# Routed layers: second norm, feed-forward and put-back in two halves of two batch pairs

### Which function is being tuned?

```
def _L1_ffn_ref(x, attention_mask, position_ids, router_w, router_b, wq, wk, wv, wo, w1, w2, ln1, ln2):
    b, s, d = x.shape                                  # 8, 512, 256
    weights = (x @ router_w)[..., 0] + router_b[0]
    k = int(CAP * s)                                   # 64
    topv, topi = jax.lax.top_k(weights, k)
    sel_mask = (weights > topv[:, -1][:, None]).astype(x.dtype)
    sel_idx = jnp.sort(topi[:, :k - 1], axis=1)
    x_sel, w_sel = x[bidx, sel_idx], weights[bidx, sel_idx]
    hn = rmsnorm(x_sel, ln1)
    ...
    a = jax.nn.softmax(sc, axis=-1)                    # 16 heads
    o = jnp.einsum('bhqk,bhkd->bhqd', a, v).transpose(0, 2, 1, 3).reshape(b, kc, d) @ wo
    x1 = x_sel + o
    x2 = x1 + jax.nn.gelu(rmsnorm(x1, ln2) @ w1) @ w2  # 256 -> 1024 -> 256
    proc = x2 * w_sel[..., None]
    out = jnp.zeros_like(x).at[bidx, sel_idx].set(proc)
    return out + x * (1.0 - sel_mask)[..., None]

    x = x + 0.5 * _L0_ffn_ref(_layernorm(x), ...)
    x = x + _L0_attn_ref(_layernorm(x), ...)
    x = x + 0.5 * _L0_ffn_ref(_layernorm(x), ...)
    x = x + 0.5 * _L1_ffn_ref(_layernorm(x), ...)      # routed layer, first time
    x = x + _L1_attn_ref(_layernorm(x), ...)
    x = x + 0.5 * _L1_ffn_ref(_layernorm(x), ...)      # routed layer, second time
```

### What does the change do?

The second norm, the turning, the up and down matmuls, GELU and the put-back are split into two halves of two pairs. The first half's norm follows the addition of pair 1 on VectorE, its turning stands ahead of turn_p of pair 3, and its up and down matmuls stand between the last pieces of pairs 2 and 3. The second half follows. Three sequences are put back among the second half's matmuls and five after them. Up matmuls have 256 columns in place of 512, twice as many; the passing rows are added sequence by sequence between the other pieces. The banks are assigned anew, and the two pairs of a half share one bank for the down results, so VectorE reads them when both are done.

```diff
+        HALF = PAIRS // 2
+        HALF_COLS = HALF * P
         RMS_STEPS = 2 * PAIRS + 1 + RSQRT_STEPS + PAIRS
-
-        def rms_square(dve, call, pr, src):
-            at = call * RMS_STEPS + 2 * pr
+        HALF_STEPS = 2 * HALF + 1 + RSQRT_STEPS + HALF
+
+        def half_at(a):
+
+            return RMS_STEPS + a * HALF_STEPS
...
-        def rms_scale(dve, call, src, gain):
+        def rms_scale(dve, at, lo, hi, src, gain):
+            c = [col[:, i, lo:hi] for i in range(3)]
             dve.wait_ge(rms_step, at)
-            dve.tensor_scalar(col[:, 0, :], col[:, 0, :], 1.0 / D, RMS_EPS, ALU.mult, ALU.add).then_inc(rms_step, 1)
-            rsqrt_newton(dve, rms_step, at + 1, col[:, 0, :], col[:, 1, :], col[:, 2, :])
+            dve.tensor_scalar(c[0], c[0], 1.0 / D, RMS_EPS, ALU.mult, ALU.add).then_inc(rms_step, 1)
...
-        PUT_BANK = (2, 4, 6, 0)
+        H_BANK, UP_BANK, DOWN_BANK = (3, 2), ((4, 5, 3), (0, 1, 2)), (6, 7)
+        PUT_BANK = (3, 5, 3, 5, 0, 3, 5, 0)
+        PUT_FREE = (0, 0, 1, 2, 0, 3, 4, 5)
+
+        def up_slot(a, f):
+
+            return ps[:, UP_BANK[a][f % 3], 0:HALF_COLS]
...
+        def turn_half(pe, a):
+            pe.wait_ge(rms_step, half_at(a + 1))
+            if a == 0:
+                pe.wait_ge(s_step, 6 * (PAIRS - 1) + 4)
+            for k in range(KD):
+                for i in range(HALF):
+                    at = k * HALF_COLS + i * P
+                    last = pe.transpose(ps[:, H_BANK[a], at:at + P], h[:, HALF * a + i, k * P:(k + 1) * P], ident[:, :])
+            last.then_inc(h_turned, 1)
+
+        def up(pe, a, part):
+            pe.wait_ge(h_out, KD + KD * (a + 1))
+            for f in range(4 * part, 4 * part + 4):
+                if f >= 3:
+                    pe.wait_ge(gel_out, FFN // P * a + f - 2)
+                for k in range(KD):
+                    last = pe.matmul(up_slot(a, f), w1[:, k, f * P:(f + 1) * P], h_t[:, k, half_cols(a)],
+                                     start=(k == 0), stop=(k == KD - 1))
+                last.then_inc(up_done, 1)
+
+        def down(pe, a, i):
+            for f in range(FFN // P):
+                if i == 0:
+                    pe.wait_ge(gel_out, FFN // P * a + f + 1)
+                pr = HALF * a + i
+                last = pe.matmul(ps[:, DOWN_BANK[a], i * D:(i + 1) * D], gel[:, f, pr * P:(pr + 1) * P],
+                                 w2[:, f, :], start=(f == 0), stop=(f == FFN // P - 1))
+            last.then_inc(down_done, 1)
+
+        def put(pe, b):
+            pr, i = b // 2, b % 2
+            pe.wait_ge(proc_step, 4 * max(pr + 1, HALF * (pr // HALF + 1) if i == 1 else 0))
+            if PUT_FREE[b] > 0:
+                pe.wait_ge(put_out, PUT_FREE[b])
+            rows = slice(i * ROWS, (i + 1) * ROWS)
+            for t in range(TILES):
+                out = ps[:, PUT_BANK[b] + t // 2, (t % 2) * D:(t % 2 + 1) * D]
+                pe.matmul(out, slot_hot[rows, pr, t, :], proc_hi[rows, pr, :], start=True, stop=False)
+                last = pe.matmul(out, slot_hot[rows, pr, t, :], proc_lo[rows, pr, :], start=False, stop=True)
+            last.then_inc(put_done, 1)
...
-                                  (turn_p, 2), (project, 1), (values, 2), (turn_p, 3), (turn_o, 2), (values, 3),
-                                  (project, 2), (turn_o, 3), (project, 3)):
+                                  (turn_p, 2), (project, 1), (values, 2), (turn_half, 0), (turn_p, 3), (turn_o, 2),
+                                  (values, 3)):
                     piece(pe, pr)
-                turn_h(1, 2 * RMS_STEPS)
-                pe.wait_ge(h_out, 4)
-                for f in range(FFN // P):
-                    if f >= 4:
-                        pe.wait_ge(gel_out, f - 3)
-                    for k in range(KD):
-                        last = pe.matmul(ps[:, 2 + f % 4, :], w1[:, k, f * P:(f + 1) * P], h_t[:, k, :],
-                                         start=(k == 0), stop=(k == KD - 1))
-                    last.then_inc(up_done, 1)
-                for pr in range(PAIRS):
-                    for f in range(FFN // P):
-                        if pr == 0:
-                            pe.wait_ge(gel_out, f + 1)
-                        last = pe.matmul(ps[:, (6, 7, 0, 1)[pr], 0:D], gel[:, f, pr * P:(pr + 1) * P],
-                                         w2[:, f, :], start=(f == 0), stop=(f == FFN // P - 1))
-                    last.then_inc(down_done, 1)
-                for b in range(BATCH):
-                    pr, i = b // 2, b % 2
-                    pe.wait_ge(proc_step, 4 * max(pr + 1, 2 if b == 2 else 0))
-                    if b == 3:
-                        pe.wait_ge(proc_step, 4 * PAIRS)
-                    if b >= 4:
-                        pe.wait_ge(put_out, b - 3)
-                    rows = slice(i * ROWS, (i + 1) * ROWS)
-                    for t in range(TILES):
-                        out = ps[:, PUT_BANK[b % 4] + t // 2, (t % 2) * D:(t % 2 + 1) * D]
-                        pe.matmul(out, slot_hot[rows, pr, t, :], proc_hi[rows, pr, :], start=True, stop=False)
-                        last = pe.matmul(out, slot_hot[rows, pr, t, :], proc_lo[rows, pr, :], start=False, stop=True)
-                    last.then_inc(put_done, 1)
+                up(pe, 0, 0)
+                project(pe, 2)
+                turn_o(pe, 3)
+                up(pe, 0, 1)
+                project(pe, 3)
+                down(pe, 0, 0)
+                down(pe, 0, 1)
+                turn_half(pe, 1)
+                up(pe, 1, 0)
+                up(pe, 1, 1)
+                put(pe, 0)
+                put(pe, 1)
+                down(pe, 1, 0)
+                put(pe, 2)
+                down(pe, 1, 1)
+                for b in range(3, BATCH):
+                    put(pe, b)
...
+                def scale_half(a):
+                    rms_scale(dve, half_at(a) + 2 * HALF, HALF * a, HALF * (a + 1), x1, ln2)
...
+                def processed(pr):
+                    dve.wait_ge(down_done, HALF * (pr // HALF + 1))
+                    dve.tensor_tensor(proc[:, pr, :], ps[:, DOWN_BANK[pr // HALF], (pr % HALF) * D:(pr % HALF + 1) * D],
+                                      x1[:, pr, :], ALU.add).then_inc(proc_step, 1)
...
+                softmax_shift(dve, 0)
+                softmax_shift(dve, 1)
+                divide(dve, 0)
+                softmax_shift(dve, 2)
+                divide(dve, 1)
+                add_and_square(0)
+                softmax_shift(dve, 3)
+                add_and_square(1)
+                scale_half(0)
+                divide(dve, 2)
+                pass_by(0)
+                divide(dve, 3)
+                add_and_square(2)
+                add_and_square(3)
+                scale_half(1)
+                for b in (1, 2, 3):
+                    pass_by(b)
+                processed(0)
+                processed(1)
+                put_back(0)
+                put_back(1)
+                pass_by(4)
+                pass_by(5)
+                put_back(2)
+                pass_by(6)
+                pass_by(7)
+                processed(2)
+                processed(3)
+                for b in range(3, BATCH):
+                    put_back(b)
...
+                def half_copy(a):
+                    act.wait_ge(h_turned, 2 + a)
+                    for k in range(KD):
+                        act.activation(h_t[:, k, half_cols(a)], ps[:, H_BANK[a], half_cols(k)],
+                                       ACT.Copy).then_inc(h_out, 1)
+
+                def gelu(a, part):
+                    for f in range(4 * part, 4 * part + 4):
+                        act.wait_ge(up_done, FFN // P * a + f + 1)
+                        act.activation(gel[:, f, half_cols(a)], up_slot(a, f), ACT.Gelu_apprx_tanh).then_inc(gel_out, 1)
...
-                                  (p_copy, 2), (exponential, 3), (p_copy, 3), (o_copy, 2), (o_copy, 3)):
+                                  (p_copy, 2), (exponential, 3), (half_copy, 0), (p_copy, 3), (o_copy, 2)):
                     piece(pr)
-                h_copy(1)
-                for f in range(FFN // P):
-                    act.wait_ge(up_done, f + 1)
-                    act.activation(gel[:, f, :], ps[:, 2 + f % 4, :], ACT.Gelu_apprx_tanh).then_inc(gel_out, 1)
+                gelu(0, 0)
+                o_copy(3)
+                gelu(0, 1)
+                half_copy(1)
+                gelu(1, 0)
+                gelu(1, 1)
```

More of the change, by code:

```diff
@@ L1188, in routed_layer, with rms_square @@
         put_out = sem("put_out")
+        HALF = PAIRS // 2
+        HALF_COLS = HALF * P
         RMS_STEPS = 2 * PAIRS + 1 + RSQRT_STEPS + PAIRS
-        def rms_square(dve, call, pr, src):
-            at = call * RMS_STEPS + 2 * pr
+        HALF_STEPS = 2 * HALF + 1 + RSQRT_STEPS + HALF
+        def half_at(a):
+            return RMS_STEPS + a * HALF_STEPS
+        def rms_square(dve, at, pr, src):
```

(46 more changed lines are left out.)

### What does the profiler show before the change?

The page is one execution under the profiler, slowest core; times in us unless marked ns, Lnnn a source line. Parts: engine busy times, 40 slices in busy tenths (PEclk is TensorE's granted clock), DMA queues, the critical chain, the costliest instruction groups (busy, mean ns, idle before and its releaser), DMA issues. The chain is left out here.

```text
span 2881.4 us, 39763 instructions
## 1 busy us (share of the span) xinstructions
PE 2485.0 (86%) x14369; PEld 1352.2 (47%) x14369; DVE 2123.2 (74%) x3942; ACT 1570.0 (54%) x2517; POOL 844.4 (29%) x816
## 2 busy tenths in 40 slices
PE   6999999989999999999999567688988888898376
PEld 3444444444444444444444355255655555565254
DVE  3479688878979886888715654489788879877754
ACT  5655454555555554545554341277667767767251
POOL 3444333434443443434444100002112112202200
PEclk9999999999999999999999666599999999999677
DMA  5000000000000000000000101000000000000101
GB/s 167 28 1 1 0 1 1 1 1 1 1 1 1 1 1 1 1 1 1 1 1 1 63 1 38 1 1 2 2 2 3 2 3 2 2 2 2 49 16 59
DMA packets 29189, 33.11 MB, mean 11 GB/s; under 512 B 6408, under 2 KB 25416, under 8 KB 28984
## 3 DMA queue, kind: packets, MB, share of 16 engines
q1 hardware_dynamic: 28008, 27.89, 3.1%
q0 software_dynamic: 976, 2.56, 0.3%
HBM read 25.59 MB, written 4.19 MB: 10 GB/s over the span
## 5 line engine op out<-in xcount | busy, mean ns | idle before, releaser
L760 POOL TENSOR_TENSOR g_lo<-g_full,g_hi 128x512 f16<-128x512 f32 x512 | 659.0, 1290 | 910.1 <-ACT g_hi L851 908.1
L851 ACT ACTIVATE g_full<-hid,b_col 128x512 f32<-128x512 f32 x512 | 351.7, 687 | 559.5 <-PE hid L152 558.1
L150 PE MATMUL hid<-y_hi,w_hi 128*128 128x512 f16 x1024 | 396.0, 387 | 37.6 <-DVE y_lo L837 34.9
L151 PE MATMUL hid<-y_lo,w_hi 128*128 128x512 f16 x1024 | 395.2, 386 | 0.0
L152 PE MATMUL hid<-y_hi,w_lo 128*128 128x512 f16 x1024 | 394.7, 385 | 0.0
L150 PE MATMUL acc<-g_hi,w_hi 128*128 128x512 f16 x1024 | 388.9, 380 | 0.0
L151 PE MATMUL acc<-g_lo,w_hi 128*128 128x512 f16 x1024 | 388.9, 380 | 0.0
L152 PE MATMUL acc<-g_hi,w_lo 128*128 128x512 f16 x1024 | 388.6, 379 | 0.0
L851 ACT ACTIVATE g_hi<-hid,b_col 128x512 f16<-128x512 f32 x512 | 349.0, 682 | 0.0
L2095 DVE TENSOR_REDUCE mla_m_col<-mla_ps 128x1 f32<-128x512 f32 (+3 forms) x512 | 225.0, 483 | 62.3 <-PE mla_ps L1937 56.5
L2220 ACT ACTIVATE mla_p_full<-mla_ps 128x1280 f32<-128x1280 f32 x128 | 158.4, 1237 | 139.5 <-PE mla_ps L1967 139.2
(11 more groups left out here) (370 smaller groups left out, 4837.7 us busy)
## 6 DMA issues: line engine op xcount, KB each, us to landing
stage<-in_L_ffn_w_dram SPq DMA_DIRECT2D x16, 512.0 KB, 4.9
x<-in_L_attn_x_dram SPq DMA_DIRECT2D x8, 512.0 KB, 8.1
routed_w<-in_L_ffn_w_dram SPq DMA_DIRECT2D x4, 1024.0 KB, 8.1
out_dram<-x SPq DMA_DIRECT2D x8, 512.0 KB, 4.5
mla_sums<-mla_sum_row SPq DMA_DIRECT2D x128, 2.0 KB
mla_wq<-in_L_attn_Wq_dram SPq DMA_DIRECT2D x1, 1024.0 KB, 7.0
mla_wout<-in_L_attn_Wout_dram SPq DMA_DIRECT2D x1, 1024.0 KB, 9.2
routed_wqkv<-in_L_ffn_wq_dram SPq DMA_DIRECT2D x2, 256.0 KB, 2.9
```

Of the source, the lines that this page charges most:

```text
L150: pe.matmul(out, w_hi, v_hi, start=first, stop=False)
L151: pe.matmul(out, w_hi, v_lo, start=False, stop=False)
L760: pool.tensor_tensor(g_lo[:, g, :], g_full[:, g, :], g_hi[:, g, :], ALU.subtract).then_inc(tail_done, 1)
L851: act.activation(out[:, g, :], hid[:, ht % 4, :], ACT.Gelu, bias=b1_col[:, ht:ht + 1], scale=1.0 / WS).then_inc(gelu_done, 1)
```

### How long did it take before?

| | |
|---|---|
| median of 3 runs | 2885.16 us (2885.03 to 2890.66) |
| profiled execution | 2883.19 us, its span 2881.4 us |
| TensorE busy in the span | 2485.0 us (86%) |
| VectorE, ScalarE busy | 2123.2 us (74%), 1570.0 us (54%) |
| mean granted TensorE clock | 0.931 of full speed |
| last attention piece to last put-back, first routed layer | 1709.39 to about 1759.3 us |
| the same, second routed layer | 2822.08 to about 2872.0 us |
| output DMAs | 8 of 512 KB, median 4.5 us from issue to landing |

### Did it help?

The edit saved 0.61% of the run time.

The changed kernel takes 2867.8 us (median of four, 2865.22 to 2869.53) against 2885.3 us before (also of four; a fourth run has joined the three of the table above). The ratio of the two is 0.9939, 95% interval 0.9927 to 0.9951: 0.6% faster, 17.5 us. The profiled executions, 2883.19 and 2869.53 us, lie 13.7 us apart: single executions of either kernel scatter by 4 to 7 us, the first of the two is faster than every other run of its kernel and the second the slowest of its four. The traces are compared with each other, the medians with medians. The experiments further down were timed beside 13 runs of the kernel before with a median of 2886.67 us (2883.34 to 2890.6), and their ratios are taken against these.

What follows compares the result with a forecast made beforehand. The prediction took a serial chain, not one busy engine, to bound the kernel where the change acts. Gains less givebacks were stated as about 8 us per layer, 16 for both, plus 1 us of drain: 17 us, so 2868 us, range 2861 to 2877.

Steps and rivals of the forecast that it cites:

- this wait: TensorE after the last attention piece: the 5.52 us wait for the norm of all four pairs is taken out.
- up matmuls that get faster: Up on TensorE: 64 halves of 256 columns come to the 14 us that 512-column matmuls take at the high clock.
- Three of eight additions moved off the end: VectorE's end: 3/8 of 9.14 us, 3.4 us, moves under the second half's down matmuls.
- passing rows that VectorE still adds when down ends: VectorE at the end of down: 1 us given back for passing rows still being added.
- TensorE's work as unchanged in amount: TensorE: its matmul work stays, a down matmul of 256 columns taking 0.22 us.
- The output drain gains 1 us: Last layer's output: with five instead of eight sequences left at the end, the drain keeps up better, 1 us more.
- About 2 us of other waits: Last attention pieces: some 2 us of waits besides the norm's are taken out.
- 1 us given back because the first norm stands before divide of pair 2: Attention of pair 2: the first norm standing before divide gives back about 1 us.
- The copy between the halves, 0.8 us: Between the two halves: 0.8 us given back for the copy.
- both pairs read only when the half is done, 1.5 us: End of a half: 1.5 us given back because both pairs are read only when it is done.
- The low clock costs 2 to 3 us in both layers together: First half's up among attention: 1.2 GHz could lose 14 us at most in both layers; 2 to 3 us expected.
- The strongest way to end slower: First half's up and down: low clock throughout, 28 us in both layers against 17 gained, 2896 us; slower by over 0.2%: 0.03.

### Why the prediction came out, and which of its steps did not

**The main cause.** Before the change TensorE waited 5.5 us in each routed layer for one norm over all four pairs, behind the last attention piece. With the first half normed during the attention and the second half during the first half's matmuls, that wait is gone. With one late norm put back, and the halves of the matmuls and the early put-back kept, the kernel took 2887.87 us, ratio to before 1.0001 (0.9991 to 1.001), against 2869.84 us for the same order with the early norm: the early norm, with the turning and copying that it lets run early, is worth 18 us, as much as the whole change gained (17.5). In the traces of these two kernels, the stretch from the last attention pieces to the last addition is 58.3 against 49.9 us in both layers. Of the 8.4 us that came back per layer, 5.8 were waiting, turning and copying ahead of the up matmuls, and 2.6 up matmuls at the low clock (1.2 GHz, half of full speed) behind the wait. The prediction put this wait first, and that step held. The same run shows that cutting the work in halves gains nothing by itself: its stretch is 2.3 us longer than the 56.0 us before the change.

**The forecast of 2868 us** was met by 2867.8, and that close a hit is luck. The prediction's layer terms, 5.5 + 2 + 3.4 gained and 1 + 0.8 + 1.5 + 1 given back, add up to 6.6 us and not to the 8 that it states; with 1 us for the output drain that is 14.2 us and 2871 us. The traces show 6.4 and 6.2 us a layer and 1.3 behind the last addition, so the sum of the listed terms was close, and the slip of 1.4 us a layer happened to match the 3.8 us by which the difference of the medians exceeds that of the traces. If the slip stands for up matmuls that get faster (15.6 us to 14 us), that did not happen: they took 17.0 us. And the terms partly cancel:

- *Three of eight additions moved off the end save 3.4 us a layer, less 1 us for passing rows that VectorE still adds when down ends.* The 1 us held: VectorE turned to the down results 1.0 us after they were ready. The saving failed. With the put-back all at the end again, the stretch from the last attention pieces to the last addition was 49.9 and 49.8 us in the two layers, against 49.5 and 49.8, and its part behind the first half, where the clock disturbs it least, 27.3 us against 26.7: 0.6 us at most in place of 2.4. The sum took TensorE's work as unchanged in amount but did not ask where it lies: the put matmuls of three sequences now stand inside the second half's down chain, which takes 9.8 us with them and 7.1 without. Work taken off the end of one engine was put into the path of another.
- *The output drain gains 1 us.* About right with the additions as they are: from the last addition to the end of the span 8.1 us in place of 9.4. But with the put-back all at the end it was 8.5, so only 0.4 of it belongs to the early put-back. The rest is that the eight additions were spread over 10.1 us there, in place of 9.1 us before: from the first output DMA to the end of the span it was 17.4 and 17.3 us, so that with eight sequences left the drain sets the end and not the last addition.
- *About 2 us of other waits.* The right size for the last attention pieces (7.3 to 5.2 us), but only 0.5 us of it is a wait. The rest is clock: the project of pair 2 takes 1.03 us at the high clock in place of 2.08, turn_o of pair 3 0.38 in place of 0.63. Left out was that turning and copying the first half also goes under other work: 3.1 to 1.2 us, 1.9 a layer. That gain and the missing put-back saving (1.8 us) nearly cancel.
- *1 us given back because the first norm stands before divide of pair 2.* Not by this path. Divide came later on VectorE, but turn_o of pair 2 stands behind turn_p of pair 3 in TensorE's order in both kernels, so nothing waited for it. What the early norm did cost lies on TensorE: the turning of the first half stands ahead of turn_p of pair 3, and from values of pair 2 to values of pair 3 it was 8.8 us in the first routed layer in place of 8.1. In the second it was 7.6 in place of 8.0, as turn_p ran at the high clock there (1.16 us in place of 1.97).
- *The copy between the halves, 0.8 us, and both pairs read only when the half is done, 1.5 us.* Both held: TensorE waited 0.75 us for the copy, and VectorE needed 3.0 us for two pairs behind down, where before it had 1.5 us for the last one.
- *The low clock costs 2 to 3 us in both layers together, against the 1.8 per layer lost already.* Too small: the first 16 of the first half's 32 up matmuls took 6.1 and 6.5 us where the high clock gives 3.5, 5.6 us in both layers, 2 more than the up matmuls lost before the change. Over the whole stretch the low clock cost about 1 us a layer less than before (an estimate from rows at either level, 5.3 and 4.3 us in the second routed layer), because the last attention pieces and the turning left it. With 25 transposes of the identity a layer put into TensorE's waits the kernel took 2860.68 us, ratio to before 0.9915, and the low clock was gone from this stretch.
- *The strongest way to end slower, the low clock through all of the first half.* It did not come: the granted clock was 0.56 over the 6.4 us of the first 16 up matmuls and 1.00 behind them, and down ran at full speed (7.07 us for 32 matmuls).

The place of the matmuls among the last attention pieces is worth little: with the last pieces first and the halves after them the kernel took 2869.84 us, ratio 0.9946 (0.9929 to 0.9963) against 0.9939 (0.9927 to 0.9951).

What stays open is the difference between 13.7 us in the two profiled executions and 17.5 in the medians. The stretches account for 6.4 and 6.2 us and the tail for 1.3; single executions of either kernel scatter by 4 us and more, and only one of each was profiled.

### What carries over to other kernels?

Where one engine waits for a reduction over everything, split the reduction first: half of the batch normed early was worth all of the gain, and the exact interleaving of the matmuls nothing that could be measured. Splitting without the early norm cost 2.3 us a layer. Before work is counted as moved off the end, ask which engine's path it is moved into: three additions of 1.13 us taken from VectorE's end lengthened TensorE's chain by 2.7 us and held VectorE up for 1.0. When short waits remain ahead of dense matmuls, look at the granted clock of the matmuls, not only at the waits.

### What did the runs show of the hardware?

The granted clock was the lower level over 9 us of nearly gapless TensorE work (busy 9.58 of 9.60 us, clock 0.50 and 0.56), after a stretch in which the engine had waited 2.88 us for the norm. In the second routed layer the clock was still 1.00 through that wait and up to 2808, and fell only behind it; in the first it was 0.51 already at the end of the wait, from 1699 to 1701. Twenty transposes of the identity in that wait and five in the next, 3.1 us of work whose results nobody reads, kept the clock at 1.00 through the same stretch and made the kernel 7 us faster in the median (2867.8 to 2860.68 us, the ratio to before going from 0.9939 to 0.9915). The Trainium skill, TensorE: Matmul & The Clock Gate, Part 1, has the throttled clock as the default that activity releases; by that rule, extra work in a wait can pay, and the trace agrees.

Cutting the up matmuls from 512 to 256 columns cost next to nothing by itself: two halves of 32 matmuls took 7.2 us each where the clock was high (7.16 and 7.17 us in the run with the last attention pieces first), 14.3 us against 15.60 us before, of which a part ran at the low clock. Where the clock was high, the matmuls of 512 columns started every 0.43 us (27 of the 32 records, from 2835.7 to 2846.9 us); all 32 at that pace would be 13.8 us, an estimate, so the cut cost half a microsecond at the most.
